# A long convolution on Trainium2: products taken out of PSUM, written contiguously and summed in halves

**Trace summary.** The page is one execution under the profiler, slowest core; times in us unless marked ns, Lnnn a source line. Parts: engine busy times, 40 slices in busy tenths (PEclk is TensorE's granted clock), DMA queues, the critical chain, the costliest instruction groups (busy, mean ns, idle before and its releaser), DMA issues. The chain is left out here.

```text
span 1699.4 us, 34312 instructions
## 1 busy us (share of the span) xinstructions
PE 1492.0 (88%) x8665; PEld 1189.4 (70%) x8666; DVE 1142.3 (67%) x3594; ACT 672.0 (40%) x1818; POOL 712.8 (42%) x1162
## 2 busy tenths in 40 slices
PE   5899999999999999779897899876761999999997
PEld 4788888888888888566665666656760776677765
DVE  4777777777777777669999999997654223223232
ACT  3777777777767777610000100001331223332232
POOL 2011111111111110158887288861767355545553
PEclk9999999999999999999999899995555999999999
DMA  5544434343434343641113011104896455555552
GB/s 163 130 109 108 101 98 101 90 108 87 107 82 103 90 105 88 233 154 49 43 49 137 17 46 49 43 18 155 191 248 131 80 102 95 97 99 100 99 100 47
DMA packets 89774, 172.21 MB, mean 101 GB/s; under 512 B 26384, under 2 KB 26384, under 8 KB 88656
## 3 DMA queue, kind: packets, MB, share of 16 engines
q1 hardware_dynamic: 63584, 122.46, 27.3%
q0 software_dynamic: 18176, 35.80, 11.8%
q10 hardware_dynamic: 7920, 12.93, 3.0%
HBM read 78.10 MB, written 44.79 MB: 72 GB/s over the span
## 5 line engine op out<-in xcount | busy, mean ns | idle before, releaser
L1097 PE MATMUL ps_y<-pairs,taps 128*128 128x288 f32 x1280 | 324.5, 410 | 35.4 <-DVE prods L1170 32.1
L1097 PEld LDWEIGHTS ps_y<-pairs,taps 128*128 128x128 f32 x1280 | 238.6, 190 | 120.8 <-POOL pairs L1041 41.6
L853 ACT ACTIVATE probs<-neg_scores,neg_max 128x256 f32<-128x256 f32 x512 | 255.2, 505 | 25.9 <-DVE neg_max L654 25.9
L1170 DVE TENSOR_TENSOR prods<-ps_y,q_g 128x224 f32<-128x224 f32 (+7 forms) x960 | 251.4, 404 | 17.7 <-issue 8.0
L654 DVE CUSTOM_DVE_ANT_0 neg_scores<-ps_scores,alibi 128x256 f32<-128x256 f32 x512 | 194.9, 418 | 90.4 <-PE ps_scores L519 61.9
L1041 POOL TENSOR_TENSOR pairs<-ctx_g 128x32 f32 (+11 forms) x512 | 215.7, 459 | 42.4 <-PE ps_y L1097 32.0
L1533 POOL DMA_INDIRECT out<-y_row,back x72 | 113.2, 1572 | 174.9 <-DMA out<-y_row,back 140.6
L863 ACT ACTIVATE probs_t<-ps_probs_t 128x512 f32<-128x512 f32 x208 | 124.0, 596 | 130.4 <-PE ps_probs_t L530 130.4
L530 PE MATMUL ps_probs_t<-ident,probs 128*128 128x128 f32 x1024 | 159.3, 280 | 8.7 <-ACT probs L853 8.7
L403 POOL COPY inv_wide<-inv_sum 128x512 f32<-128x512 f32 x32 | 20.6, 672 | 318.7 <-DVE inv_sum L670 318.7
L1920 DVE TENSOR_TENSOR st_lo<-ps_x,st_hi 128x512 fp32r<-128x512 f32 x72 | 49.8, 692 | 145.8 <-ACT st_hi L1711 145.8
(11 more groups left out here) (190 smaller groups left out, 3232.6 us busy)
## 6 DMA issues: line engine op xcount, KB each, us to landing
q_stack<-q_hi SPq DMA_DIRECT2D x128, 128.0 KB, 2.3
k_stack<-k_hi SPq DMA_DIRECT2D x128, 128.0 KB, 2.3
taps<-kernel_pad SPq DMA_DIRECT2D x64, 256.0 KB, 3.1
x_in<-in_x SPq DMA_DIRECT2D x16, 512.0 KB, 3.6
q_stack<-q_lo SPq DMA_DIRECT2D x64, 128.0 KB, 2.3
k_stack<-k_lo SPq DMA_DIRECT2D x64, 128.0 KB, 2.3
x_rows<-x_mid SPq DMA_DIRECT2D x16, 512.0 KB, 3.0
ctx_g<-in_ctx_t SPq DMA_DIRECT2D x2, 4096.0 KB, 12.2
```

Of the source, the lines that this page charges most:

```text
L853: last = act.activation(probs[h % 2][:, tt, :], neg_scores[h % 2][:, tt, :], ACT.Exp, bias=neg_max[par][:, h, tt:tt + 1], scale=-1.0, accu ...
L1097: last = pe.matmul(ps_y[par][:, lc, 0:GB * PAIRS], taps[r][:, block_cols:block_cols + P], pairs[par][:, mc, :, :], start=(mc == 0), stop=( ...
L1170: last = dve.tensor_tensor(prods[par][:, :, :, to:to + n, term], y[:, :, :, col:col + n], head_of(q_g, own, q_from, n), ALU.mult)
```

**Starting point.**

| | us |
|---|---|
| median of 3 runs | 1699.89 (1698.08 to 1701.9) |
| the profiled execution | 1701.08 |
| its span in the profile | 1699.4 |
| convolution layer, first product of group 0 to the last residual sum | 744.8 to 1158.9 |
| loop over the heads, group 0 and group 1 (first product to first output transpose) | 187.1 and 189.0 |

**Computes.**

```python
B, HD, L = k.shape                       # 16, 256, 512; head_dim = 8, so H = 32 heads
k_ = k.reshape(B, H, head_dim, L)        # k and v are both the context, q the normed x
kv = jnp.einsum('bhil,bhjl->bijhl', k_, v_)
kv_f = jnp.fft.rfft(kv, n=2 * L)
kernel_f = jnp.fft.rfft(ssm_kernel, n=2 * L)
y = jnp.fft.irfft(kv_f * kernel_f, n=2 * L)[..., :L]
out = y + kv * D[None, None, None, :, None]
out = jnp.einsum('bijhl,bhil->bjhl', out, q_)
```

**Change tried.**

`prods` is laid out by term first, so that products are written in runs of 8 lanes. ACT makes cyclic copies of q and of the context lanes, 16 words per head and batch (`q_ring`, `ctx_ring`), and the squares of the main diagonal. With `ctx_ring`, one multiplication on POOL forms the pairs of d = 1, 2, 3 and another those of d = 4; the pairs have 4 buffers and are formed 3 heads ahead. PE writes y with each batch's 36 columns at a stride of 64. DVE makes the products in 8 multiplications: 6 for the turned uses of d = 1, 2, 3 (768 products), one for d = 4 (256), and one for the 1024 products of d = 0 to 3 in their own lanes, written in place over y in PSUM. A ninth instruction (`halve`) adds those 1024 to the other 1024 into SBUF. POOL adds 512 and then 256 (`fold`), the second into `q_g`. PE now waits for `halved` where it waited for `prods_ready`. The lines that the diff takes away stand in the functions above.

```diff
@@ -959,14 +959,9 @@
 PAIRS = SD * (SD + 1) // 2
 TAP_BUFS = 4
...
+PAIR_BUFS = 4
+PAIRS_AHEAD = 3
+HALF = SD // 2
 with ExitStack() as scope:
     def sb(name, shape, dt=F32):
@@ -978,8 +973,10 @@
     sbuf("x_res_place", [P, NT, E])
     q_g = sb("q_g", [P, EC, GB * T])
     taps = [sb(f"taps{i}", [P, E]) for i in range(TAP_BUFS)]
-    pairs = [sb(f"pairs{i}", [P, EC, GB, PAIRS]) for i in range(2)]
-    prods = [sb(f"prods{i}", [P, EC, GB, SD, SD]) for i in range(2)]
+    pairs = [sb(f"pairs{i}", [P, EC, GB, PAIRS]) for i in range(PAIR_BUFS)]
+    prods = [sb(f"prods{i}", [P, EC * GB, SD, SD]) for i in range(2)]
+    q_ring = [sb(f"q_ring{i}", [P, EC * GB, 2 * SD]) for i in range(2)]
+    ctx_ring = [sb(f"ctx_ring{i}", [P, EC * GB, 2 * SD]) for i in range(2)]
     xn_g = [sb(f"xn_g{i}", [P, TT, E]) for i in range(2)]
     ps_y = [psum(f"ps_y{i}", [P, EC, E], scope) for i in range(2)]
@@ -1003,7 +1004,8 @@
     Y_START, PRODS_START, XT_START, X2_START = TAP_BUFS, 2, 2, 8
-    Z_START, XT_DONE_START = 2, 2
+    Z_START, XT_DONE_START, HALVED_START = 2, 2, 2
+    QUADS = SH // PAIR_BUFS
     def by_head(tile):
         return tile[:, :, :].rearrange("p m (b s i) -> p m b s i", b=GB, s=SH)
@@ -1011,6 +1013,31 @@
     def head_of(tile, h, i, n):
         v = by_head(tile)[:, :, :, ds(h, 1), i:i + n]
         return v.rearrange("p m b s i -> p m b (s i)")
+    def by_lane(tile, h):
+        v = tile[:, :, :].rearrange("p m (b s i) -> p (m b) s i", b=GB, s=SH)[:, :, ds(h, 1), :]
+        return v.rearrange("p n s i -> p n (s i)")
+    def turned(tile, first, n):
+        return bass.AP(tensor=tile, offset=first, ap=[[EC * GB * 2 * SD, P], [2 * SD, EC * GB], [1, n], [1, SD]])
+    def quads(eng, emit):
+        for r in range(PAIR_BUFS):
+            emit(0, r)
+        with eng.Fori(1, QUADS - 1) as k:
+            for r in range(PAIR_BUFS):
+                emit(k, r)
+        for r in range(PAIR_BUFS):
+            emit(QUADS - 1, r)
+    def head_at(k, r, ahead=0):
+        return k + (r + ahead) // PAIR_BUFS, (r + ahead) % PAIR_BUFS
+    def is_int(k, value):
+        return isinstance(k, int) and k == value
@@ -1034,35 +1061,46 @@
     @block.gpsimd
     def _(pool):
...
+        pool.sem_inc(z_ready, Z_START)
+        def form_pairs(g, k, r):
+            h = k * PAIR_BUFS + (g * SH + r)
+            pool.wait_ge(y_ready, h + (1 - PAIR_BUFS + Y_START))
+            wait_apart(pool, ctx_ring_ready, h + 1, passed)
+            own = by_lane(ctx_g, k * PAIR_BUFS + r)
+            to = pairs[r][:, :, :, :].rearrange("p m b q -> p (m b) q")
+            pool.tensor_tensor(to[:, :, SD:HALF * SD].rearrange("p n (d i) -> p n d i", i=SD),
+                               own.unsqueeze(2).to_broadcast([P, EC * GB, HALF - 1, SD]),
+                               turned(ctx_ring[r % 2], 1, HALF - 1), ALU.mult)
+            pool.tensor_tensor(to[:, :, HALF * SD:PAIRS], own[:, :, 0:HALF], own[:, :, HALF:SD], ALU.mult)\
+                .then_inc(pairs_ready, 1)
+        def fold(g, k, r):
+            h = k * PAIR_BUFS + (g * SH + r)
+            to = prods[r % 2]
+            wait_apart(pool, halved, h + (1 + HALVED_START), passed)
+            pool.tensor_tensor(to[:, :, 0:2, :], to[:, :, 0:2, :], to[:, :, 2:4, :], ALU.add).then_inc(quartered, 1)
+            wait_apart(pool, quartered, h + 1, passed)
+            pool.tensor_tensor(by_lane(q_g, k * PAIR_BUFS + r), to[:, :, 0, :], to[:, :, 1, :],
+                               ALU.add).then_inc(z_ready, 1)
+        def head_step(g, k, r):
+            if not (is_int(k, 0) and r == 0):
+                fold(g, *head_at(k, r, -1))
+            if not (is_int(k, QUADS - 1) and r + PAIRS_AHEAD >= PAIR_BUFS):
+                form_pairs(g, *head_at(k, r, PAIRS_AHEAD))
         for g in range(2):
...
+            for r in range(PAIRS_AHEAD):
+                form_pairs(g, 0, r)
             if g == 0:
                 reciprocal_sqrt(pool, all_rstd[:, GT:NT], all_moments[:, GT:NT, 1], var_eps[:, GT:NT],
                                 newton[:, GT:NT], c_rstd_step, 0, c_rstd, passed)
...
+            quads(pool, lambda k, r: head_step(g, k, r))
+            fold(g, QUADS - 1, PAIR_BUFS - 1)
         pool.wait_ge(x2_moments, GT)
         reciprocal_sqrt(pool, all_rstd[:, 0:GT], all_moments[:, 0:GT, 1], var_eps[:, 0:GT],
@@ -1090,12 +1128,13 @@
             pe.wait_ge(pairs_ready, h + 1)
             pe.wait_ge(tap_load[r], k * 16 + (g * (SH // TAP_BUFS) * 16 + 16))
-            pe.wait_ge(prods_ready, h + (1 - 2 + PRODS_START))
+            pe.wait_ge(halved, h + (1 - 2 + HALVED_START))
             for lc in range(EC):
                 for mc in range(lc + 1):
                     block_cols = (lc - mc) * P
-                    last = pe.matmul(ps_y[par][:, lc, 0:GB * PAIRS], taps[r][:, block_cols:block_cols + P],
-                                     pairs[par][:, mc, :, :], start=(mc == 0), stop=(mc == lc))
+                    last = pe.matmul(ps_y[par][:, lc, :].rearrange("p (b q) -> p b q", b=GB)[:, :, 0:PAIRS],
+                                     taps[r][:, block_cols:block_cols + P],
+                                     pairs[r][:, mc, :, :], start=(mc == 0), stop=(mc == lc))
             last.then_inc(y_ready, 1)
         for g in range(2):
@@ -1121,7 +1160,37 @@
     @block.scalar
     def _(act):
         act.sem_inc(c_xt_kept, XT_START)
+        def ring_of(to, tile, h):
+            return act.activation(to[:].rearrange("p n (u i) -> p n u i", u=2),
+                                  by_lane(tile, h).unsqueeze(2).to_broadcast([P, EC * GB, 2, SD]), ACT.Copy)
+        def turn_ctx(g, k, r):
+            h = k * PAIR_BUFS + (g * SH + r)
+            if not (is_int(k, 0) and r < 2 and g == 0):
+                act.wait_ge(pairs_ready, h - 1)
+            act.wait_ge(y_ready, h + (1 - PAIR_BUFS + Y_START))
+            own = by_lane(ctx_g, k * PAIR_BUFS + r)
+            ring_of(ctx_ring[r % 2], ctx_g, k * PAIR_BUFS + r)
+            act.activation(pairs[r][:, :, :, :].rearrange("p m b q -> p (m b) q")[:, :, 0:SD], own, ACT.Square)                        .then_inc(ctx_ring_ready, 1)
+        def turn_q(g, k, r):
+            act.wait_ge(prods_ready, k * PAIR_BUFS + (r + g * SH + 1 - 2 + PRODS_START))
+            ring_of(q_ring[r % 2], q_g, k * PAIR_BUFS + r).then_inc(q_ring_ready, 1)
+        def head_step(g, k, r):
+            if not (is_int(k, QUADS - 1) and r + 1 >= PAIR_BUFS):
+                turn_q(g, *head_at(k, r, 1))
+            if not (is_int(k, QUADS - 1) and r + PAIRS_AHEAD >= PAIR_BUFS):
+                turn_ctx(g, *head_at(k, r, PAIRS_AHEAD))
         for g in range(2):
+            act.wait_ge(ctx_load, 16 * g + 16)
+            for r in range(PAIRS_AHEAD):
+                turn_ctx(g, 0, r)
             with act.Fori(0, GB // 2) as k:
                 for par in range(2):
                     n = k * 2 + (par + g * GB)
@@ -1133,12 +1202,15 @@
                         .then_inc(c_xt_kept, 1)
             if g == 0:
                 act.dma_start(x_res[:, GT:NT, :], x1_tiles[:, GT:NT, :]).then_inc(x1_load[1], 16)
+            act.wait_ge(c_xt_kept, (g + 1) * GB + XT_START)
+            turn_q(g, 0, 0)
+            quads(act, lambda k, r: head_step(g, k, r))
     @block.vector
     def _(dve):
         dve.sem_inc(prods_ready, PRODS_START)
         dve.sem_inc(x2_ready, X2_START)
-        dve.sem_inc(z_ready, Z_START)
+        dve.sem_inc(halved, HALVED_START)
         def row(tile, t):
             return tile[:, ds(t, 1), :].rearrange("p o e -> p (o e)")
@@ -1152,29 +1224,38 @@
                 dve.tensor_scalar(xn_g[par][:, tt, :], row(x_res, t), all_moments[:, ds(t, 1), 0], all_rstd[:, ds(t, 1)],
                                   ALU.subtract, ALU.mult).then_inc(c_xn, 1)
...
+        def multiply(g, k, r):
+            h = k * PAIR_BUFS + (r + g * SH)
             dve.wait_ge(y_ready, h + (1 + Y_START))
+            dve.wait_ge(q_ring_ready, h + 1)
             dve.wait_ge(z_ready, h + (1 - 2 + Z_START))
...
+            to, q = prods[r % 2], q_ring[r % 2]
+            y = ps_y[r % 2][:].rearrange("p c (b q) -> p (c b) q", b=GB)
+            for d in range(1, HALF):
+                dve.tensor_tensor(to[:, :, SD - d, d:SD], y[:, :, d * SD:d * SD + SD - d], q[:, :, 0:SD - d], ALU.mult)
+                last = dve.tensor_tensor(to[:, :, SD - d, 0:d], y[:, :, d * SD + SD - d:d * SD + SD], q[:, :, SD - d:SD],
+                                         ALU.mult)
+            last.then_inc(near_read, 1)
+            dve.tensor_tensor(to[:, :, HALF, :].rearrange("p n (u i) -> p n u i", u=2),
+                              y[:, :, HALF * SD:PAIRS].unsqueeze(2).to_broadcast([P, EC * GB, 2, HALF]),
+                              q[:, :, HALF:HALF + SD].rearrange("p n (u i) -> p n u i", u=2),
+                              ALU.mult)
+            near = y[:, :, 0:HALF * SD].rearrange("p n (d i) -> p n d i", i=SD)
+            wait_apart(dve, near_read, h + 1, passed)
```

(38 more changed lines are left out.)

36 lines of the change are left out of this document (removed).

**Predicted.** DVE was taken as the bound at 5.66 us a head, PE next at 4.97. Group loops 20.6 and 20.9 us shorter, together 41.5 off 1701.08, gave 1659.6, or 1658.4 against the median; it said 1659, range 1655 to 1685.

**Effect.** Change in run time: -2.9%.

The changed kernel takes 1650.82 us (median of 4 runs, 1645.2 to 1653.92) against 1699.83: a ratio of 0.9711, 95% interval 0.9688 to 0.9734. The profiled execution is the slowest of the four, 1653.92 with a span of 1652.2.

The account below looks back on a forecast made before the run.

Parts of the forecast that it names:

- The bound moves from DVE to PE: In the convolution layer's loop, DVE sets the 5.66 us period; after the change PE binds, DVE busy about 33 of 40.
- PE's floor of 4.97 us a head: In the loop, PE's products without a gap take 4.97 us a head, read as 60 products less 20.
- At most 0.69 us of 5.66: Most that any DVE change can save per head in the loop before PE binds; 64 times, or 44 us.
- DVE's work: Per head in the loop: multiplications, wait and halve sum to 4.12 us, 4.19 from first multiplication to halve's write.
- The lower end for a write to PSUM: In-place multiplication over y costs 1.06 ns a word, like SBUF; the rival, 2.12 ns, gave 1682 at 12%.
- the rival of short runs: Short runs, not the stepped write, make DVE's multiplications cost 1.84 ns; they stay at 3.77 us, kernel 1681; chance 8%.
- The relation of the round of two heads: With two PSUM bank sets, half of (5.19 + 4.19 + 0.14) = 4.76 us a head; DVE free up to 4.61.
- PE's output with gaps at no cost: PE writing 36 of 64 columns costs nothing; the rival has gaps slow products, slower than before from 13%, chance 6%.
- POOL 3.97: POOL's pairs, folds and wait on itself per head in the loop: 3.97 us, between 3.50 and 5.36.
- ACT: ACT's two copies and a square per head take at most 1.8 us on an idle engine, at no cost in the loop.
- The start, 0.6 us: At group 0's start, three context copies stand before the copies of q on ACT, adding 0.6 us to the path.
- The range: Kernel time from 1655 (cheapest folds and start, run differences) to 1685 (dearest of three middle rivals), leaving out 10%.

**Why the prediction was wrong, point by point.**

- **The bound moves from DVE to PE.** Right: PE 40.00 of 40, DVE 32.56 for "about 33".
- **PE's floor of 4.97 us a head.** This is the step that failed, as a term of the sum: 4.85. It was taken from 60 products less 20, in a stretch whose second and third heads each waited for their pairs by an amount that the products' overlap hides. 62 periods x 0.12 = 7.4 us, which is the 7.5 that the two loops gained beyond the forecast. With 4.85 the same sum gives 1651.6, for 1650.82 measured. That it comes so near is in part luck: the other misses, +1.9 at the start, -2.2 between the groups, and +0.9 and +1.3 where the change touches nothing, partly cancel, and the runs differ by more than is left. "At most 0.69 us of 5.66" was wrong by the same reading; it is 0.81.
- **DVE's work.** Right: six multiplications 1.21 for 1.23, d = 4 0.33 for 0.34, in place 1.22 for 1.23, the wait 0.15 for 0.16, together 4.13 to 4.14 for 4.19. The lower end for a write to PSUM was the right one, and the rival of short runs falls: 3.16 us for the same runs written contiguously.
- **The relation of the round of two heads**, half of (5.19 + DVE + 0.14). Right in its first term, PE's start to DVE's 5.19 (748.16 to 753.35), and in the one run that tests it, with more DVE work: a loop of 169.3 for 169, where the rival gave 162. The run with near terms in SBUF agrees (5.34 for 5.37) but doesn't test it, since DVE's own work fills the period there. Only the point from which it counts moves down with the floor: 2 x 4.85 - 5.19 - 0.14 = 4.37 and not 4.61.
- **PE's output with gaps at no cost.** Right: 4.85 in both layouts. The rule of the Trainium skill behind that rival ("PSUM — Partial Sum Buffer", Specifications), that a pattern that is not contiguous slows products significantly, doesn't show here for runs of 36 words: 0.2425 us a product with and without gaps.
- **POOL 3.97.** Mis-sized, without effect: its four instructions last 1.74 + 0.46 + 1.26 + 0.72 = 4.18, and with its wait on itself (0.27 for 0.16), which the 3.97 included, it is 4.38 from start to end (840.22 to 844.60). The long multiplication costs 2.0 ns a word ((1.74 - 0.46) / 640) and not 1.38; POOL still waits 0.3 to 0.5 us a head for `halve`.
- **ACT.** Right within the loop (0.63 + 0.61 + 0.40 = 1.64 for at most 1.8).
- **The start, 0.6 us.** Mis-sized, 2.5. The forecast counted ACT's queue and missed that POOL's operations, 1.73 to 1.92 us long instead of 0.4 to 0.7, hold up DVE's normalisation beside them: 1.6 of the 1.9 us went when they were made short.
- **The range.** Its low end allowed 1.5 us for cheaper folds and 2 us for differences between runs, but had the floor as a fixed number although it was read from a stretch with waits. The changed kernel's runs also spread over 8.7 us. A part of that is seen in the profiles: in the ten profiled executions, whose code is the same up to the layer, the layer's first instruction comes between 727.15 and 733.76.

The gain is thus: 5.66 us a head became 4.85. On DVE the multiplications went from 3.77 us to 2.91 with their wait, by contiguous writes and fewer instructions, and the sum of six terms, 1.89 with its wait, gave way to one halving of 1.22. That puts DVE's 4.13 far enough below PE, and 4.85 is what PE's products need.

**What to carry to other kernels.**

The floor of the engine that comes next decides what a change to the bound is worth, so read it from a stretch in which that engine waits for nothing, and check this in its weight loads and not in its products, whose overlap hides waits of up to 0.16 us here (0.406 less 0.2425). When a stepped access is moved from a write to a read it is still paid, more dearly here (1.74 to 2.92 us); in this kernel it went away when both sides were contiguous. Keep one operand of a VectorE operation in PSUM where GpSimd is busy in SBUF: here that was worth 1.2 us on VectorE and 1.0 on GpSimd for each pair of operations.
